# Projections of q and k: one fp32 matmul in place of three on high and low parts

## The diff under test

The three fp32r matmuls of a chunk become one fp32 matmul, from the raw weights and the state itself, in every layer. The arrays wh, wl, xh and xl go, with the instructions that filled them and their semaphores. A raw weight buffer is now free when the second tile's chunk has been projected, so all four loads of layer + 2 are issued in the second body of a layer.

```diff
@@ loads (SyncE)
-                if layer == 2:
-                    sync.wait_ge(proj_mm[k], 2)
-                else:
-                    sync.wait_ge(split_done[k], layer - 2)
+                sync.wait_ge(proj_mm[k], 2 * layer - 2)
                 load_raw(sync, wts, loaded, w_qk, layer, k)
...
-            if layer:
-                sync.wait_ge(proj_mm[1], n + 1)
-                raw_piece(layer + 2, 0)
-                sync.wait_ge(proj_mm[3], n + 1)
-                raw_piece(layer + 2, 1)
...
-            if layer == 0:
-                raw_piece(2, 0)
-                raw_piece(2, 1)
+            raw_piece(layer + 2, 0)
+            raw_piece(layer + 2, 1)
@@ GpSimd
-        def split_low(n, half):
...
-                nc.gpsimd.tensor_tensor(wl[...], wraw[...], wh[...].bitcast(F32), ALU.subtract).then_inc(split_done[k], 1)
...
-                split_low(n - 1, 1)
             if live(n):
-                split_low(n, 0)
                 rope_add(n, 0)
@@ TensorE
-            layer = n // 2
-            if layer == 0:
-                pe.wait_ge(loaded["wraw"][0], 64)
-            else:
-                pe.wait_ge(x_staged, n - 1)
-            if layer and n % 2 == 0:
-                pe.wait_ge(split_done[k], layer)
+            layer, t = n // 2, n % 2
+            pe.wait_ge(loaded["wraw"][layer % 2], 64 * (layer // 2 + 1))
+            if n >= 2:
+                pe.wait_ge(state_ready, n - 1)
...
-            nc.tensor.matmul(dst, xh[:, n % 2, :], w_hi, start=True, stop=False)
-            nc.tensor.matmul(dst, xh[:, n % 2, :], w_lo, start=False, stop=False)
-            nc.tensor.matmul(dst, xl[:, n % 2, :], w_hi, start=False, stop=True).then_inc(proj_mm[k], 1)
+            nc.tensor.matmul(proj_bank[b], shifted(2 * layer, t), wraw[:, layer % 2, qk_columns(k)], start=True,
+                             stop=True).then_inc(proj_mm[k], 1)
@@ ScalarE, in a body
                 exps(n - 1, 0)
-            if live(n):
-                stage_high(n)
-                split_high(n, 0)
-            if live(n - 1):
                 evac_p(n - 1, 0)
             if live(n):
                 squares(n, 0)
...
                 squares(n, 1)
-                split_high(n, 1)
@@ VectorE, in a body
                 residual2(n - 2)
-            if live(n):
-                stage_low(n)
             if live(n - 1):
                 largest_score(n - 1, 1)
```

More of the change, by code:

```diff
@@ L93, in build @@
             ("tab", [P, DEPTH, TILES, 4, DH]))}
-        wts |= {name: sb(whole, name, [P, 2, QK_COLS], F32R) for name in ("wh", "wl")}
         loaded = {name: sem(whole, f"{name}_dma") for name in ("shared",)}
         loaded |= {name: [sem(whole, f"{name}{par}_dma") for par in range(2)] for name in ("wraw", "wv", "wo", "w1", "w2")}
-        split_hi, split_done = ([sem(whole, f"{name}{k}") for k in range(4)] for name in ("split_hi", "split_done"))
         psum = whole.enter_context(nc.psum_tensor("psum", [P, 8, 512], F32))
@@ L106, in build @@
             build_layers(nc, layers, sb, sem, psum, bank, ident, ones_mean, eps_col, xs, wts, loaded, w_qk, w_v,
-                         w_o, w_1, w_2, split_hi, split_done)
+                         w_o, w_1, w_2)
         with ExitStack() as last:
@@ L547, in _, with build_layers @@
             nc.vector.tensor_copy(xs[0:DH, 0, tile(t)], xs_bank[t][0:DH, 0:P])
[L550 to L556, removed]
+def build_layers(nc, ctx, sb, sem, psum, bank, ident, ones_mean, eps_col, xs, wts, loaded, w_qk, w_v, w_o, w_1, w_2):
+    wraw, wv, wo, w1, w2, cols, tab, centre, mask = (
+        wts[k] for k in ("wraw", "wv", "wo", "w1", "w2", "cols", "tab", "centre", "mask"))
     ident_b = sb(ctx, "ident_b", [P, P], BF16)
     mask_b = sb(ctx, "mask_b", [P, TILES, 4, 2 * WIN], BF16)
-    xh = sb(ctx, "xh", [P, 2, P], F32R)
-    xl = sb(ctx, "xl", [P, 2, P], F32R)
     qk = sb(ctx, "qk", [P, 4, 2, 512])
@@ L606, in build_layers @@
     mask_ready = sem(ctx, "mask_ready")
-    x_hi = sem(ctx, "x_hi")
-    x_staged = sem(ctx, "x_staged")
     proj_mm = sems("proj_mm", 4)
@@ L1041, in _ @@
         load_table(nc, act, LN_EXP_SET)
[L1044 to L1059, removed]
         def squares(n, k):
@@ L1203, in _ @@
         nc.vector.tensor_copy(mask_b[:, :, :, :], mask[:, :, :].unsqueeze(2).broadcast_to([P, TILES, 4, 2 * WIN])).then_inc(mask_ready, 1)
[L1206 to L1211, removed]
         def rotate(n, k):
```

## What the kernel has to compute

```python
def attn_layer(x, Wqkv, qs, ksc, Wo):            # x: (1, 256, 128), fp32
    qkv = x @ Wqkv                               # Wqkv: (128, 3 * 1024)
    q, k, v = jnp.split(qkv, 3, -1)              # 16 heads of 64
    q = l2norm(q) * qs
    k = l2norm(k) * ksc
    q = q * cos * scale + rotate_half(q) * sin * scale
    k = k * cos * inv + rotate_half(k) * sin * inv
    return local_attention(q, k, v) @ Wo         # windows of 32, softmax

for i in range(6):
    x = attn_layer(shift_tokens(x), ...) + x
    x = ffn_layer(shift_tokens(x), ...) + x      # layer norm, W1, gelu gate, W2
```

## Where the time went without the edit

| what | value |
|---|---|
| time, median of 3 runs | 288.65 us (287.24 to 289.68) |
| the profiled execution | 287.75 us, span 285.7 us on the slowest core |
| spans of the eight cores | 280.5 to 285.7 us |
| PE busy | 251.8 us (88%), 4374 instructions |
| PEld (weight loads) | 183.7 us (64%) |
| ScalarE busy | 192.6 us (67%) |
| VectorE busy | 191.9 us (67%) |
| GpSimd busy | 148.9 us (52%) |

### One profiled run, no edit

How to read it: one execution, slowest core, us unless ns; L and a number is a source line. 1 busy time by engine, 2 the same in 40 slices (tenths; PEclk the granted TensorE clock), 3 DMA queues, 4 the chain that set the end, 5 groups by cost and what they waited for, 6 DMA issues and landing times. The chain is left out here.

```text
span 285.7 us, 10686 instructions; the slowest of 8 cores (280.5 to 285.7 us)
## 1 busy us (share of the span) xinstructions
PE 251.8 (88%) x4374; PEld 183.7 (64%) x4374; DVE 191.9 (67%) x382; ACT 192.6 (67%) x401; POOL 148.9 (52%) x165
## 2 busy tenths in 40 slices
PE   6797577999999999999997999999999999999652
PEld 2574224676767866767676678667776776776531
DVE  2258874594875958947858759589487695794424
ACT  2361455659778689595795786886967859659451
POOL 4400189367575494765754845937657357165000
PEclk9699959999999999999999999999999999999997
DMA  4894003634615317134154152150420510103000
GB/s 58 265 305 119 0 0 76 154 90 113 146 48 125 84 41 178 51 99 133 36 135 110 39 131 77 48 147 2 111 98 2 125 32 21 41 2 77 5 0 18
DMA packets 14575, 23.87 MB, mean 84 GB/s; under 512 B 2752, under 2 KB 6720, under 8 KB 14528
## 3 DMA queue, kind: packets, MB, share of 16 engines
q1 hardware_dynamic: 14240, 23.13, 31.2%
q10 hardware_dynamic: 288, 0.07, 0.1%
HBM read 17.47 MB, written 0.13 MB: 62 GB/s over the span
## 5 line engine op out<-in xcount | busy, mean ns | idle before, releaser
L776 POOL TENSOR_TENSOR qk<-qk 128x512 f32<-128x512 f32 x48 | 61.4, 1281 | 38.4 <-DVE qk L1222 38.4
L1222 DVE TENSOR_TENSOR qk<-psum,tab 128x1024 f32<-128x1024 f32 x48 | 58.4, 1219 | 10.6 <-ACT sqr L1066 10.3
L789 POOL TENSOR_TENSOR qk<-qk,rn 128x512 f32<-128x512 f32 x48 | 49.1, 1044 | 9.9 <-ACT rn L1077 8.1
L769 POOL TENSOR_TENSOR wl<-wraw,wh 128x512 fp32r<-128x512 f32 x20 | 25.6, 1280 | 24.3 <-ACT wh L1051 24.3
L146 ACT ACT_TABLE_LOAD x28 | 35.9, 1283 | 2.4 <-PEq L1475 1.6
L1066 ACT ACTIVATE sqr<-psum 128x512 f32<-128x512 f32 x48 | 28.5, 593 | 7.8 <-PE psum L829 4.0
L1229 DVE TENSOR_REDUCE ss<-sqr 128x8 f32<-128x512 f32 x48 | 31.4, 674 | 0.0
L1123 ACT COPY oT<-psum 128x512 f32<-128x512 f32 x24 | 14.1, 587 | 23.2 <-PE psum L852 22.7
L852 PE MATMUL psum<-ident,qk 128*128 128x128 f32 x192 | 26.3, 276 | 1.2 <-POOL qk L789 1.2
L841 PE MATMUL psum<-wv,xs 128*64 128x512 f32 x96 | 25.9, 616 | 0.4 <-DVE qk L1222 0.3
L1236 DVE TENSOR_REDUCE mx<-psum 128x8 f32<-128x512 f32 x24 | 16.6, 692 | 13.4 <-PE psum L885 13.0
(11 more groups left out here) (154 smaller groups left out, 504.7 us busy)
## 6 DMA issues: line engine op xcount, KB each, us to landing
wraw<-in_w_qk SPq DMA_DIRECT2D x24, 256.0 KB, 4.1
v_even<-v_odd SPq DMA_DIRECT2D x36, 130.0 KB, 2.4
wv<-in_w_v SPq DMA_DIRECT2D x12, 256.0 KB, 3.4
wo<-in_w_o SPq DMA_DIRECT2D x12, 256.0 KB, 3.4
w<-in_w SPq DMA_DIRECT2D x12, 170.5 KB, 3.2
w<-in_w SPq DMA_DIRECT2D x6, 192.0 KB, 3.6
v_even<-v_odd SPq DMA_DIRECT2D x12, 65.0 KB, 2.0
rope_in<-in_rope SPq DMA_DIRECT2D x1, 256.0 KB, 6.0
```

The lines of the kernel that those rows point to most:

```text
L769: nc.gpsimd.tensor_tensor(wl[:, layer % 2, qk_columns(k)], wraw[:, layer % 2, qk_columns(k)], wh[:, layer % 2, qk_columns(k)].bitcast(F32) ...
L776: nc.gpsimd.tensor_tensor(c, c, s[:, :, ::-1, :], ALU.add).then_inc(rope_added[k], 1)
L789: nc.gpsimd.tensor_tensor(h, h, w, ALU.mult).then_inc(qk_done[k], 1)
L1222: nc.vector.tensor_tensor(qk[:, k, :, :].rearrange("p w (h d) -> p w h d", d=DH), src, table, ALU.mult).then_inc(roped[k], 1)
```

## A guess before measuring

Bound by a chain changing engines, from chunk 0's projection on TensorE through ScalarE's squares to VectorE and GpSimd. 5 x 0.3 + 5 x 0.1 - 0.5 = 1.5 us, less a little: +1.2 us, 289.9 us, range 286.9 to 293.2.

## Timing with the edit

Slower: a run takes 1.1% more time than it did.

The changed kernel takes 291.63 us (median of 4 runs, 291.43 to 292.13) against 288.52 us for the kernel before in the same session: ratio 1.0111, 95% interval 1.0066 to 1.0156. That is 3.1 us slower, inside the predicted range, above its likeliest value of 289.9 us. All ratios here are taken over executions in the chip's usual, faster state.

The account below looks back on a forecast made before the run.

Parts of the forecast that it names:

- TensorE does not get cheaper: Projection chunks on TensorE: 0.94 us as three fp32r matmuls, 1.02 us as fp32; 0.08 us more a chunk, 3.2 us in all.
- Staging is off the path: State staging on VectorE, 0.51 us waiting and 0.29 us work a unit: removal only lengthens the wait for chunk 0's squares.
- TensorE's wait for the staged state: TensorE waiting for the staged state: its removal takes a little off the cost, from 1.5 to +1.2 us.
- 0.3 us in every second body: Reciprocal waiting for TensorE's attention, three chunks ahead of it: 0.24 us or a little more, summed as 5 x 0.3.
- In the other five bodies slack hides most, say 0.1 us: The five units where the reciprocal does not already wait: some slack hides most of the longer chunks, summed as 5 x 0.1.
- the way to a slower end: Two fp32 chunks back to back cost more; output projection and feed-forward chain slip 0.5 us in each of ten units: 293.6 us.
- 0.5 us won in body 0: A weight split of 0.62 us right ahead of body 0's first squares goes away: 0.5 us won, once.
- the 1% that the forecast held likelier not to be passed: Whole kernel time: within 1% had chance 0.58, slower by over 1% 0.31, faster by over 1% 0.11.

## Afterwards

### Why the prediction was right in direction and range, and short on the size

**The main cause.** One fp32 matmul of 128x128 by 512 columns takes TensorE longer than the three fp32r matmuls it replaced (0.86 us against 0.70 in an unbroken run), and part of that time lies on the path in every body, the step of the software pipeline that repeats twice a layer. An even body grew from 18.56 to 18.87 us and an odd one from 19.53 to 19.93. With three fp32r matmuls put into the changed kernel, and none of the staging, the bodies went back to 18.55 and 19.52 us, and the whole kernel to 0.9968 of the one before (0.9931 to 1.0006), from 1.0111.

**"TensorE does not get cheaper": right, but mis-sized.** The prediction took 0.94 us for a chunk of 512 columns before and 1.02 us after, from the first start to the last end of its records, so 0.08 us a chunk. This is the term that failed. By distances of starts in an unbroken run the old chunk is about 0.70 us (3 x 0.23) and the new one 0.86 us (2 x 0.43): 0.16 us more, twice the term, and 0.17 us between the transposes on both sides. The tails do not make the difference, since a last matmul is recorded 0.17 us (0.40 against 0.23) and 0.16 us (0.59 against 0.43) past the next start. It is the front: behind transposes the first fp32r matmul is recorded 0.31 us ahead of the second in place of 0.23, so the old chunk was counted 0.08 us too long. The Trainium skill says, in FP8 and Floating Point Precision, section TensorE Precision Notes, that true fp32 makes four passes through the array. The trace agrees in this way: half of 0.43 us is 0.215 us, close to the distance of 0.23 us of one fp32r matmul. On that reading four passes replaced three.

**Staging is off the path: right in the kernel before, not quite after.** The prediction let the 0.8 us that VectorE spent on staging the state turn into a longer wait for the squares. They did: the idle time before the rotary product rose by 6.3 us and that before the largest score by 3.0 us (medians of the cores), a little more than the 8.1 us (5.2 idle, 2.9 of work) that the staging had held. With three fp32r matmuls the even body is 18.56 us with staging and 18.55 us without. With the fp32 matmul it is 19.12 us with staging and 18.87 us without: TensorE's wait for the staged state, harmless before, counts once the longer matmuls stand behind it. So the matmul alone would have cost 0.96 us a pair of bodies, and taking the staging away gave 0.25 us of it back.

**0.3 us in every second body: near.** Measured 0.40 us in odd bodies. The path was the one named, through the squares of chunk 0 and VectorE's reciprocal, which waits for TensorE's attention: with three fp32r matmuls for chunks 0 and 1 alone, 0.33 us of it went away, for chunks 3 and 2 alone 0.08.

**In the other five bodies slack hides most, say 0.1 us: wrong.** Measured 0.31 us. The prediction looked only at the reciprocal. Behind it TensorE works without a break through the last chunk, the transposes and the output projection, which starts 0.37 us later, and the feed-forward chain hangs on that. It was the way to a slower end that the prediction named (the output projection and the feed-forward chain slip too), at 0.35 us a body on average in place of 0.5. But the condition it gave, that two chunks back to back cost more than a lone one, was not the reason: a lone one costs 0.17 us more between its neighbours, two in a run 0.16 us each.

**0.5 us won in body 0: not seen as a steady gain.** The split ahead of the first squares is gone, but the stretch from the table load to the first exponentials takes 14.68 to 15.88 us on the eight cores, against 15.3 us on seven of eight before. On one core the 0.64 us were won; on three others more than 0.5 was lost.

**The sum.** The forecast put 2.0 us on the chunks in ten regular bodies, took off 0.3 us for TensorE's wait for the staged state and 0.5 us in body 0, and came to 1.2 us. Measured in the regular bodies, the matmul alone is 5 x 0.96 = 4.8 us and the staging gives back 5 x 0.25 = 1.25 us: 3.55 us net. In the whole kernel it is 3.1 us, 1.1%, just over the 1% that the forecast held likelier not to be passed. That this lies below 3.55 us comes of single pauses: the kernel before loses some 0.9 us in one body to a pause of TensorE, the changed one 0.7 us in two bodies to pauses of GpSimd, some smaller ones come on either side, and no run shows what brings them. So far as is known this part is luck.

### What to carry to other kernels

Price a matmul by the distances of starts in an unbroken run, or between the same neighbours on both sides, and not from its own first start to its last end: the first start can be recorded early, which hid half of the difference here. Counting instructions misleads too: one fp32 matmul for three fp32r ones is 0.86 for 0.70 us, and what ScalarE, GpSimd and VectorE were spared (12.6, 25.7 and 2.6 us) won 0.25 us in every second body and nothing in the others, because they had waited anyway. When a cost lands on an engine that works in order without a break, follow it to the end of the unbroken stretch before calling slack. And compare the regular bodies beside the whole time: single pauses of up to 1.4 us, in other places in each kernel, are a good part of a difference of 3 us.

### What was not expected of the hardware

In the profiled execution of the changed kernel one core, the slowest, ran its TensorE at half clock for some 6 us in body 1. It had been busy 0.79 and 0.45 us of the two microseconds before, and was busy all through the slow stretch. Windows of PE on that core (busy us, granted clock, DMA share, GB/s):

```profile
48.00:49.00 1.00, 0.79 (x6) 1.00 0.64 146
49.00:50.00 1.00, 0.45 (x34) 0.86 0.53 121
50.00:51.00 1.00, 1.00 (x57) 0.50 0.87 227
...
55.00:56.00 1.00, 1.00 (x3) 0.50 0.00 0
56.00:57.00 1.00, 1.00 (x35) 0.72 0.00 0
```

A clock of 0.50 is 1.2 GHz of 2.4. That body took 23.84 us, against 20.72 to 21.27 us on the seven others. One core each of the two kernels with half of the chunks changed, and one of the kernel with three fp32r matmuls, show the same (23.53, 23.51 and 23.48 us), and none of the kernel with the staging back, which was the slowest. So it isn't what made the regular bodies longer, which are so on all eight cores; the median span of the cores grew too, from 284.9 to 287.5 us. It does put 3 us into the page of the slowest core that are not the change's, which is why the bodies above were compared over all eight cores.
